# GpSimd's preparation of the next chunk dealt out over pairs 4 to 10 of the sequence stage

### Which function is being tuned?

```python
dt, Bm, Cm = split(xc @ x_proj_w.T)          # 1, 16 and 16 columns
dt = softplus(dt * dt_proj_w + dt_proj_b)    # 32 channels
dA = exp(dt[..., None] * -exp(A_log))        # 32 channels x 16 states
dBx = dt[..., None] * Bm[:, :, None, :] * xc[..., None]
h = dA * h + dBx                             # over the 8 tokens
y = sum(h * C, states) + D * xc
out = (y * silu(z)) @ out_proj_w.T
```

### What was edited?

GpSimd does the same operations in another order. The multiplication that starts the preparation stays behind pair 4. The four subtractions, which stood behind pairs 4, 5, 6 and 7, stand behind pairs 5, 7, 8 and 10. ScalarE's second term of dt comes one decay later, and its second term of u moves from behind decay 26 to behind decay 29, ahead of the decay of unit 24 that is made in place.

```diff
                     products(n, par, j)
                     if j == 4 and more:
                         inputs(n + 1, (par + 1) % 3)
+                    if j == 5 and more:
                         left(0, n + 1)
-                    if j == 5 and more:
+                    if j == 7 and more:
                         last(0, n + 1)
-                    if j == 6 and more:
+                    if j == 8 and more:
                         left(1, n + 1)
-                    if j == 7 and more:
+                    if j == 10 and more:
                         last(1, n + 1)
...
                 decay(n, 21)
+                decay(n, 22)
                 if more:
                     middle(0, n + 1)
-                decay(n, 22)
...
                 decay(n, 26)
-                if more:
-                    middle(1, n + 1)
                 decay(n, 27)
...
                     if k == 28 and more:
                         kept(n + 1, nxt, 1)
+                    if k == 29 and more:
+                        middle(1, n + 1)
                     if k == 29:
                         decay_in_place(n, par, 24)
```

### What did one profiled run look like?

How to read it: one execution, slowest core, us unless ns; L and a number is a source line. 1 busy time by engine, 2 the same in 40 slices (tenths; PEclk the granted TensorE clock), 3 DMA queues, 4 the chain that set the end, 5 groups by cost and what they waited for, 6 DMA issues and landing times. The chain is left out here.

```text
span 10377.5 us, 200007 instructions
## 1 busy us (share of the span) xinstructions
PE 8302.5 (80%) x61242; PEld 3543.2 (34%) x61242; DVE 8804.0 (85%) x10615; ACT 6518.4 (63%) x12597; POOL 6399.7 (62%) x4046
## 2 busy tenths in 40 slices
PE   6999999999889998777777777777777777777760
PEld 3555555555555554222222222222222222222210
DVE  7777777777777775999999999999999999999984
ACT  5666666666666665666666666666666666666643
POOL 3222222222323321889888888898988989888870
PEclk9999999999999998899999999999999999999975
DMA  2222332222333332111111111111111111111129
GB/s 69 70 70 70 77 74 70 70 70 70 77 78 76 76 75 54 35 37 39 34 41 35 35 40 34 38 38 34 42 34 37 39 34 41 35 36 40 34 56 267
DMA packets 855791, 590.87 MB, mean 57 GB/s; under 512 B 621424, under 2 KB 725872, under 8 KB 848464
## 3 DMA queue, kind: packets, MB, share of 16 engines
q1 hardware_dynamic: 751440, 423.61, 17.7%
q0 software_dynamic: 49152, 100.76, 2.7%
q10 hardware_dynamic: 54016, 51.91, 1.6%
HBM read 109.27 MB, written 103.81 MB: 21 GB/s over the span
## 5 line engine op out<-in xcount | busy, mean ns | idle before, releaser
L1217 POOL TENSOR_TENSOR b_hh<-b_hh,b_cn 128x1024 f32<-128x1024 f32 x1600 | 3742.3, 2362 | 365.0 <-DVE b_hh L1516 364.1
L1516 DVE TENSOR_TENSOR_SCAN b_hh<-b_dA,b_ub 128x512 f32<-128x512 f32 x2800 | 3360.9, 1203 | 0.0
L278 POOL DMA_DIRECT2D kvsel<-kv x1536 | 1104.9, 722 | 2814.8 <-issue 2413.4
L1357 ACT ACTIVATE b_dA<-b_db,b_negA 128x448 f32<-128x448 f32 x2800 | 1731.0, 633 | 847.5 <-PE b_db L1609 815.7
L1501 DVE TENSOR_TENSOR b_ub<-b_ub,b_bn 128x512 f32<-128x512 f32 x2800 | 1891.5, 676 | 276.0 <-PE b_ub L1609 258.5
L1609 PE MATMUL b_ub<-b_rows,b_pick 96*64 96x512 bf16 x6400 | 1367.5, 424 | 927.4 <-DVE b_hh L1516 843.3
L1609 PEld LDWEIGHTS b_ub<-b_rows,b_pick 96*64 96x64 bf16 x6400 | 359.5, 108 | 3145.8 <-DVE b_hh L1516 2407.2
L1609 PE MATMUL b_db<-b_rows,b_pick 96*64 96x512 bf16 x6400 | 1198.5, 395 | 257.1 <-ACT b_dA L1357 256.7
L554 DVE SCALAR_TENSOR_TENSOR oacc<-vpad,vec,oacc 128x1064 f32<-128x1064 f32 (+1 forms) x982 | 1257.5, 1301 | 11.5
L1645 PE MATMUL b_acc<-b_hh,b_gather 64*32 64x512 f32 x12800 | 952.6, 654 | 36.0 <-POOL b_hh L1217 34.5
L769 PE MATMUL upper<-x3pad,wconv 128*128 128x448 f32 x2016 | 821.8, 549 | 0.0
(11 more groups left out here) (190 smaller groups left out, 13505.3 us busy)
## 6 DMA issues: line engine op xcount, KB each, us to landing
b_rows<-b_term SPq DMA_DIRECT2D x2400, 64.0 KB, 2.0
kvsel<-kv SPq DMA_DIRECT2D x1600, 64.0 KB, 2.2
kvsel<-kv POOLq DMA_DIRECT2D x1536, 64.0 KB
xpad<-in_x SPq DMA_DIRECT2D x18, 1568.0 KB, 10.7
ys<-ysb ACTq DMA_DIRECT2D x16, 1600.0 KB, 9.4
b_yc<-ys SPq DMA_DIRECT2D x100, 256.0 KB, 2.7
xr<-b_xo SPq DMA_DIRECT2D x100, 256.0 KB, 2.7
x<-x3pad SPq DMA_DIRECT2D x16, 1568.0 KB, 18.2
```

The costliest lines, as they stand in the source:

```text
L278: eng.dma_start(kvsel[:, slot, j, :, WPIX * t:WPIX * (t + 1)].unsqueeze(1), kv[:, bass.ds(at[t], 1), :, :]).then_inc((s_kv, s_kg)[j][slot] ...
L1217: nc.gpsimd.tensor_tensor(out=now, in0=now, in1=cn[:, par, :].unsqueeze(1).broadcast_to([C, 2, HT]), op=ALU.mult).then_inc(s_pm, 1)
L1357: nc.scalar.activation(later(dA[:, k % DEEP, :]), later(db[k % 2][:, :]), ACT.Exp, scale=negA[:, 8 * q + e:8 * q + e + 1]).then_inc(s_a, 1)
L1516: nc.vector.tensor_tensor_scan(hh[:, k // 2 % PDEEP, HT * (k % 2):HT * (k % 2 + 1)], rate, new, 0.0, ALU.mult, ALU.add).then_inc(s_sc, 1)
```

### What were the times without the change?

| What | Value |
|---|---|
| time, median of 3 runs | 10386.51 us (10379.49 to 10393.47) |
| the profiled execution | 10379.57 us, span 10377.5 us |
| VectorE busy | 8804.0 us (85%) |
| TensorE matmul busy | 8302.5 us (80%) |
| ScalarE busy | 6518.4 us (63%) |
| GpSimd busy | 6399.7 us (62%) |
| in the window 4300 to 10000 us, all of it in the sequence stage | VectorE 5388.73, GpSimd 5091.69, TensorE 4460.27, ScalarE 3625.99 us of 5700 |
| VectorE's waits from 6000 to 9000 us | for TensorE's copies of u 119.1 us, for GpSimd's state products 26.3 us |

### Did it help?

The kernel now needs 0.85% more time.

The kernel after the change takes 10471.26 us (median of 4 runs, 10467.25 to 10472.51) against 10385.4 us before (10379.49 to 10393.47): a ratio of 1.0085, 95% interval 1.0072 to 1.0097. That is slower by 86 us, or 0.87 us for each of the 99 chunks that prepare a next one. The profiled execution has a span of 10470.4 us.

What follows compares the result with a forecast made beforehand. VectorE was taken to bound the sequence stage; a 1.1 us stall, less 0.6 saved, plus 0.7 in TensorE's queue gave 1.2 us per chunk, over 99 chunks about 120 us: 10505 us, range 10410 to 10620.

Steps and rivals of the forecast that it cites:

- what the dealt-out order saves: VectorE's scan of channel 30: GpSimd's product comes about 1.3 us earlier, so its 0.53 us wait goes, counted as 0.6 saved.
- The length of the chain: GpSimd's preparation to u's last term: 28.8 us, ending 6579.1 or 6578.7; its four transfers all there at 6582.6 to 6583.0.
- VectorE's stall and the waits saved: After scan 30, VectorE waits for TensorE's first copy of next chunk's u: stall about 1.1 us, less the 0.6 saved.
- TensorE's queue behind it, already just late for the next units, carries a further 0.7: TensorE's work queued in order behind the late first copy of u: 0.7 us more per chunk.
- The strongest way to the other side: Transfers land early enough for TensorE to catch up; 0.53 us saved per chunk stands, giving 10335 us; chance of faster 0.13.

### Why was the prediction right, and which of its sizes were wrong?

The forecast was 10505 us, slower than before, in a range from 10410 to 10620; measured were 10471 us. The direction and the cause held. One term of the sum failed, and what the dealt-out order saves was priced far too low; that these two misses nearly cancel was not foreseen, so the total owes part of its closeness to luck.

VectorE's waits show where the time went. They are means in us per chunk, over chunks 2 to 97 of each trace:

| VectorE waits | before | after | after, with the last term of u one pair earlier |
|---|---|---|---|
| for TensorE's copy for the next chunk's first unit | 0 | 1.23 | 0 |
| at scans 28 and 30 | 0.65 | 0 | 0 |
| for the copies behind the first | 2.38 | 2.19 | 1.52 |
| put down to issue | 0.17 | 0.47 | 0.17 |
| sum | 3.20 | 3.89 | 1.69 |

**The cause: the last bf16 term of u comes too late.** Its subtraction moved from behind pair 7 to behind pair 10 on GpSimd. It ends 28.34 us after the preparation starts, where it ended after 19.28, and its four transfers land 3.87 us later; TensorE's first copy for the next chunk waited 2.62 us for them, and nearly every chunk shows it (259.8 us from 4350 to 9950 us, 94 times). With this one subtraction a pair earlier and everything else of the change left in, the kernel took 10215.12 us and the wait was 2.6 us in all; a pair later it took 10861.56 us; moved alone in the old kernel it made 10732.2 us. These runs settle the cause.

**The length of the chain: right.** The forecast summed durations to 28.4 to 28.8 us for the term and 3.9 to 4.3 us for the transfers; measured were 28.34 and 3.87. SyncE's transfers of 64 KB land a median 2.0 us after issue, and each one queued ahead adds about 0.6 us (22 transfers in 13.89 us). The Trainium skill, "DMA: Bandwidth & Descriptors", section "Anatomy of one DMA — SWDGE (gpsimd) path", gives a transfer issued by GpSimd a fixed cost of about 2.0 us, mostly the confirmation of its end; no run here shows a landing time for such a transfer.

**VectorE's stall and the waits saved: right, as far as they go.** A stall of 1.1 us per chunk at the next chunk's first unit was forecast, and 1.23 us measured on average over the stage. The forecast 0.6 us saved is also there: the waits of scan 30 for its state product (0.53 us) and of scan 28 for the sums (0.12 us) are gone.

**The failed step: "TensorE's queue behind it, already just late for the next units, carries a further 0.7".** The forecast counted these 0.7 us from the old kernel, with no row behind them. Measured from there, VectorE's waits for the copies behind the first one did not grow but fell by 0.19 us per chunk (2.38 to 2.19), and the idle times put down to issue grew by 0.30 (0.17 to 0.47). So the sum 1.1 - 0.6 + 0.7 = 1.2 came out in the waits as 1.23 - 0.65 - 0.19 + 0.30 = 0.69; the stage grew by 0.76 us per chunk. The queue behind the late copy is indeed slow: in one chunk the 16 matmuls of the next sums took 1.94 us at a granted clock of 0.53, near the lower of its two levels (1.2 and 2.4 GHz), and with the last term a pair earlier 1.09 us at 1.00. But the old kernel already took 1.96 us there, at 0.50. The first sums of a chunk were over 1.5 us long in 78 of 99 chunks before the change and in 83 after it, so there was little left to lose.

That the lost clock makes the later copies late is shown in the changed kernel: with three dummy matmuls per chunk in the wait, none of the 99 first groups of sums was over 1.5 us long, the waits for the later copies fell from 2.19 to 1.02 us, and the kernel from 10471 to 10394 us. The Trainium skill, "TensorE: Matmul & The Clock Gate", section "Part 1: The HAM clock gate (the "warmup" mystery)", has the throttled state as the default, which activity releases; the trace agrees, as the added matmuls brought the mean granted clock from 0.92 to 0.97.

**The other mis-sized term: what the dealt-out order saves.** The forecast gave it 0.6 us per chunk, 10335 us at best for a kernel whose transfers come in time. The kernel with the last term a pair earlier came to 10215.12 us, and the old kernel with dt's half of the change alone to 10202.13: 1.73 and 1.87 us per chunk. Beside the two waits of the scans (0.65 us), VectorE's waits for the copies behind the first one shrank by 0.86 us per chunk (2.38 to 1.52), most of it at units 2, 3 and 9; together that is 1.51 of the 1.73 us. In both kernels the first sums were over 1.5 us long in 1 of 99 chunks, against 78 in the old kernel. That the lost clock is what made those copies late in the old kernel is argued from the traces; the fill was tried only in the changed kernel.

The late term, measured against that better order, cost 256 us, or 2.59 us per chunk (10471.26 - 10215.12 over 99), where the forecast had 1.1 + 0.7 = 1.8. The waits show 1.23 us for the first copy, 0.67 for the later ones and 0.30 put down to issue.

So 2.59 - 1.73 = 0.86 us per chunk remain, near the forecast 1.2: the saving that was missed and the cost that was missed lie largely in the same later copies. The strongest way to the other side, that the transfers land in time and the saving stands, was the right alternative: it is what one pair less brings, at 120 us below the time given for it. Two things stay open. Why the issue idle times grow is one: they are 44 to 46 us from 4350 to 9950 us in each kernel with the term behind pair 10 (40.3 behind pair 11), the filled one included, and 16 to 17 us in the others. The other is where 22.7 us ahead of the sequence stage come from; 17.9 of them go when the term stands a pair earlier.

### What carries over to other kernels?

When preparation for the next round is dealt out to shorten waits, find the consumer of its last piece, add up the chain from its earliest start to the landing of its transfers, and put the last piece where that sum still meets the consumer: here one pair earlier is worth 256 us of 10471. Price a wait of TensorE at more than its length: look at the granted clock of the stretch behind it and at what the same group of matmuls takes there. A half of a change run alone, or one constant of it moved by one step either way, separates gain and cost that a single time shows only as their difference.

### What did the runs show of the hardware that was not expected?

TensorE's granted clock fell with no long idle time ahead of it. Before the change, single idle times of 0.58 and 0.99 us stood ahead of sums of 1.96 us, in a stretch of 15 us granted 0.77; with the last term of u a pair earlier, idle times of 0.57 and 0.37 us stood at the same place, the stretch was granted 1.00 and the sums took 1.09. Work that computes nothing can shorten a kernel: three dummy matmuls per chunk, 2.84 us long, made the changed kernel 77 us faster although VectorE's stall at the next chunk's first unit grew by 0.57 us per chunk.
